# The negated maxima of the last attention: turned by transposes instead of products with the identity

**Profiler page.** The page is one execution under the profiler, slowest core; times in us unless marked ns, Lnnn a source line. Parts: engine busy times, 40 slices in busy tenths (PEclk is TensorE's granted clock), DMA queues, the critical chain, the costliest instruction groups (busy, mean ns, idle before and its releaser), DMA issues. The chain is left out here.

```text
span 2511.3 us, 52526 instructions
## 1 busy us (share of the span) xinstructions
PE 2316.9 (92%) x18239; PEld 2037.4 (81%) x18239; DVE 1314.5 (52%) x3930; ACT 874.3 (35%) x2136; POOL 510.2 (20%) x617
## 2 busy tenths in 40 slices
PE   9968999997993899998999899999798999999997
PEld 9957999996882799997888777777657898888986
DVE  3663333335996311113988745556477274472744
ACT  2411222223881233332333323344344343342530
POOL 1223232321442444431222110000021010010100
PEclk9979999998995899998999888999899999999999
DMA  3124546531111687762000000000002634527265
GB/s 119 29 55 134 159 143 180 150 86 43 49 33 39 203 241 216 216 193 59 20 15 6 1 14 8 7 7 7 13 14 64 191 89 112 165 59 200 78 163 156
DMA packets 234355, 234.60 MB, mean 93 GB/s; under 512 B 29672, under 2 KB 214846, under 8 KB 234078
## 3 DMA queue, kind: packets, MB, share of 16 engines
q1 hardware_dynamic: 220638, 203.56, 29.2%
q0 software_dynamic: 11328, 27.08, 3.3%
q10 hardware_dynamic: 2240, 1.99, 0.3%
HBM read 274.56 MB, written 35.25 MB: 123 GB/s over the span
## 5 line engine op out<-in xcount | busy, mean ns | idle before, releaser
L574 PE MATMUL f_pg<-f_vxT,f_w 128*128 128x128 f32 x2076 | 258.1, 279 | 5.5 <-DVE f_vxT L644 3.1
L574 PEld LDWEIGHTS f_pg<-f_vxT,f_w 128*128 128x128 f32 x2076 | 249.5, 195 | 10.9 <-DVE f_vxT L644 4.6
L586 PE MATMUL f_po<-f_wd,f_hid 128*128 128x192 f32 x1416 | 250.0, 326 | 1.2 <-DVE f_vout L670 0.7
L586 PEld LDWEIGHTS f_po<-f_wd,f_hid 128*128 128x128 f32 x1416 | 227.3, 190 | 2.0 <-issue 1.7
L546 POOL DMA_INDIRECT f_answers<-f_vout,f_to_row x118 | 116.5, 987 | 395.5 <-DVE f_vout L668 239.9
L655 DVE TENSOR_TENSOR f_hid<-f_silu,f_pg 128x128 f32<-128x128 f32 x330 | 80.4, 284 | 212.2 <-ACT f_silu L623 197.9
L623 ACT ACTIVATE f_silu<-f_pg 128x128 f32<-128x128 f32 x330 | 77.1, 276 | 287.8 <-PE f_pg L580 270.4
L628 ACT ACTIVATE f_hid<-f_pg,f_b 128x128 f32<-128x128 f32 x378 | 109.5, 368 | 178.2 <-PE f_pg L580 94.8
L644 DVE COPY f_vxT<-f_pt 128x256 f32<-128x256 f32 x118 | 49.7, 421 | 202.1 <-PE f_pt L566 200.0
L580 PE MATMUL f_pg<-f_vxT,f_wr 64*128 64x128 f32 x2076 | 148.8, 285 | 0.0
L2573 POOL TENSOR_TENSOR s_small<-s_small,s_half 128x2 f32<-128x2 f32 x64 | 44.3, 693 | 496.7 <-DVE s_small L2910 496.7
(11 more groups left out here) (414 smaller groups left out, 4845.6 us busy)
## 6 DMA issues: line engine op xcount, KB each, us to landing
f_wd<-in_L_ffn_W SPq DMA_DIRECT2D x63, 576.0 KB
f_wd<-in_L_ffn_WdT SPq DMA_DIRECT2D x55, 576.0 KB
f_w<-in_L_ffn_W SPq DMA_DIRECT2D x63, 384.0 KB
f_w<-in_L_ffn_WgT SPq DMA_DIRECT2D x55, 384.0 KB
f_w<-in_L_ffn_WuT SPq DMA_DIRECT2D x55, 384.0 KB
s_w<-in_w SPq DMA_DIRECT2D x64, 288.0 KB, 3.8
s_w<-in_w SPq DMA_DIRECT2D x64, 192.0 KB, 4.2
s_y<-s_y SPq DMA_DIRECT2D x128, 96.0 KB
```

The lines of the kernel that those rows point to most:

```text
L574: pe.matmul(pg[j][:, a * ROWS:(a + 1) * ROWS], lift[a][r][:, j * 128:j * 128 + 128], xT[r][:, 0, :], start=(a == 0), stop=False, skip_grou ...
L586: last = pe.matmul(po[:, 0:D], hid[r][:, j, :], wd[r][:, j, :], start=(at == 0), stop=(at == FC - 1))
```

**Timings so far.**

| | before |
|---|---|
| time, median of 3 runs | 2501.23 us (2499.91 to 2502.05) |
| span of the profiled execution (its only time) | 2511.3 us |
| TensorE products (PE) busy | 2316.9 us, 92% of the span |
| TensorE weight loads (PEld) busy | 2037.4 us, 81% |
| VectorE (DVE) busy | 1314.5 us, 52% |
| ScalarE (ACT) busy | 874.3 us, 35% |
| GpSimd (POOL) busy | 510.2 us, 20% |
| the last attention in the trace | about 1448 to 1808 us |

**Reference program.**

```python
def _L3_attn_ref(x, w_qkv, w_proj, b_proj):
    SCALE = HEAD_DIM ** (-0.5)                     # 12 heads of 16
    qkv = jnp.einsum('bnc,oc->bno', x, w_qkv)
    qkv = qkv.reshape(B, N, 3, H, D).transpose(2, 0, 3, 1, 4)
    q, k, v = (qkv[0], qkv[1], qkv[2])
    attn = jnp.einsum('bhnd,bhmd->bhnm', q, k) * jnp.float32(SCALE)
    attn = jax.nn.softmax(attn, axis=-1)
    out = jnp.einsum('bhnm,bhmd->bhnd', attn, v)
    out = out.transpose(0, 2, 1, 3).reshape(B, N, C)
    return jnp.einsum('bnc,oc->bno', out, w_proj) + b_proj
...
h = h + _L3_attn_ref(_layernorm(h, axis=-1), L3_attn_w_qkv, L3_attn_w_proj, L3_attn_b_proj)
```

**Patch.** The six products of `low` with the identity become six transposes of the same slices into the same places. A transpose names the same two operands in the same order.

```diff
@@ -1723,9 +1723,9 @@
                     pe.wait_ge(S["low"], n * ROUNDS + ROUNDS)
                     for g in range(GROUPS):
                         for t in range(2):
-                            last = pe.matmul(s_bank[:, g, t * H2:t * H2 + H2],
-                                             low[:, t, 4 * g:4 * g + 4, :].rearrange("p h e -> p (h e)"),
-                                             k.ident[0:H2, 0:H2], start=True, stop=True)
+                            last = pe.transpose(s_bank[:, g, t * H2:t * H2 + H2],
+                                                low[:, t, 4 * g:4 * g + 4, :].rearrange("p h e -> p (h e)"),
+                                                k.ident[0:H2, 0:H2])
                     last.then_inc(S["low_turned"], 1)
```

**After the run.** Run time went down by 0.86%.

| | before | after |
|---|---|---|
| time, median of 11 runs each | 2503.23 us (2498.43 to 2516.06) | 2483.23 us (2477.08 to 2525.73) |
| ratio, 95% interval | 1 | 0.9914 [0.9892, 0.9936] |
| span of the profiled execution | 2511.3 us | 2480.1 us |

The kernel became faster by 20 us in the medians, and by 0.9% (21 to 22 us) in the ratio. In a later comparison, on other runs, it was 0.9909 [0.9876, 0.9942].

The account below looks back on a forecast made before the run. TensorE was taken to pace the last attention, busy 19.63 us of a 20 us step; 0.71 us saved in each of 16 sequences makes 11.4 us, nearly all at the end, so 2490 us, range 2481 to 2497 us.

Parts of the forecast that it names:

- the size of a transpose: Last attention, turning the maxima: a transpose is one pass of 0.117 us, so six take 0.70 us instead of 1.41.
- the clock: Last attention: a shorter group brings two more half-clock stretches, adding 24 us, giving 2514 us; slower by over 0.2%: chance 0.08.
- a fall of the clock that no longer comes: Last attention: one fewer half-clock stretch would give 12 us more gain; no separate chance given.
- The step: Last attention: halved passes on pacing, in-order TensorE save 0.71 us a sequence, 11.4 us over 16, nearly all at the end.
- The wider weight load of 128 columns: New transposes load 128 columns, the measured ones 96, so 0.117 us is a close match, not exact; no size given.
- The end of the stage: Last attention: a few tenths of a us may be lost in waits at either end of the stage.
- VectorE's earlier start: Last attention: VectorE, adding turned maxima to queries, only gets them sooner; the work behind waits for TensorE; no separate gain.

**Why the prediction was right, and which term was too small.**

The prediction was 2490 us, in a range of 2481 to 2497. It came to 2483.23 us: 20 us saved by the medians, and 21 to 22 by the ratio of 0.9914, where 11 were forecast. The direction and the mechanism held; two terms were too small, the size of a transpose and the clock. That the time still fell into the range, 2 us above its lower end, is in part luck: no step of the sum gives a gain of this size, and the forecast's own price for a fall of the clock that no longer comes, 12 us on top of 11, would have given about 2478 us, below it.

**The main cause: TensorE makes half the passes, and shorter ones, in a stage that it paces.** The step said that a product is two passes and a transpose one, that TensorE is busy 19.63 of 20 us in a step and works in program order, and that what leaves it there leaves the end. It held. The group went from 12 passes in 1.41 us to 6 in 0.59, the steady step from 20.00 to 19.18 us, and from the first to the last of the 16 groups the stage took 285.5 us instead of 298.6 in traces where the clock stayed at 1.00: 13.1 us. With every transpose issued twice, 12 passes again, the group took 1.08 us and the step 19.68 us. So of the 0.82 us a step, 0.49 is the halved number of passes and 0.33 that a pass of a transpose is shorter than one of a product.

**The size of a transpose was the first term that missed.** The prediction took 0.117 us for each, the same as for a pass of a product (1.41 / 12), and so had the halved number alone. The 0.117 came from four transposes of another line, from their first start to the start of the next group, 0.47 us. That stretch includes what a group costs once, spread over only four: six of the new transposes held TensorE for 0.59 us and twelve for 1.08, so a further one takes 0.082 us and a group about 0.10 us once (an estimate); four would by this take 0.43. Six took 0.098 us each. So 0.82 us left each sequence instead of 0.71, and 13.1 instead of 11.4 in all. The wider weight load of 128 columns, for which the prediction called its match not exact, cost nothing: in the traces the transposes start 0.082 us apart behind the first of a group, those of the other line with 96 columns as well as the new ones, and the passes of the old products about 0.111.

**The clock was named, and put at nothing in the sum.** The prediction held it for the strongest danger that a shorter group lets the clock fall in more places, and added that a fall that no longer comes would give 12 us. In the first trace of the kernel before, the clock fell behind a wait of 1.47 us in the second step, and it cost 13.5 us; the kernel after had no such fall in two traces, and a second trace of the kernel before had none either. What it costs on average was measured by filling that wait with idle products: the kernel before became 0.55% faster in one comparison and 0.36% in another (6 to 10 us in medians), while the kernel after with fillers was at 2485.82 us, against 2483.23 and 2488.56 without. Over all runs the two kernels are 20.7 us apart in the mean without fillers and 14.5 with them, close to the passes alone. So the 7 to 8 us beyond 13.1 are most likely loss to the clock in that step, of which the kernel before had more; that is argued from means of runs, and not shown by traces.

Whether the fall itself is rarer after the change, and why, stays open. The wait is 1.47 us in both; one of two traces of the kernel before had the fall, none of two of the kernel after, and the one with transposes issued twice had it. A mean granted clock of 0.950 or less, as in the traces with the fall, came in 20 of 56 runs of the kernel before and in 4 of 18 of the kernel after, which are too few to tell the kernels apart. The Trainium skill says in "TensorE: Matmul & The Clock Gate", Part 1, that the chip's watch over TensorE's activity runs on its own and doesn't start over with a kernel. One program with and without the fall agrees with that; by that rule the place of the wait in time would matter, and no run here moved it on purpose.

**The end of the stage lost more than was allowed for.** The prediction put what either end loses in waits at a few tenths of a us. From the last group to the next stage's matrix work took 38.4 to 39.1 us in the three traces of the kernel after, with the wait filled or not, and 34.5 to 39.2 us in the four of the kernel before: 2.4 us more in the mean, with the granted clock well below 1.00 there (0.64 for 8 us of it in the first trace of the kernel after). That takes back a part of what the passes saved.

**The danger that transposes themselves lower the clock did not come in the steady steps.** There the granted clock was 1.00 with six transposes of the maxima a step, and also with twelve (219 instructions and 19.63 us busy in 20 us at 1.00). The same page of the Trainium skill, Part 4, says that transposes don't count as TensorE activity as products do and that full clock doesn't engage for them. In this stage they stand among many products, and no steady step here shows such a cost. Whether they have a part in the longer end of the stage is not shown; one trace of the kernel before, with products, had 39.2 us there too.

**VectorE's earlier start brought nothing of its own**, as forecast: its waits for the turned maxima fell from 32.4 us in the undisturbed trace of the kernel before to 19.3, 13.1 us in 16 waits, which is the passes again; behind the group the work waits for TensorE.

**What to carry to other kernels.**

A float32 product with the identity that only moves data cost two passes here where a transpose cost one, and its passes were longer too (0.111 us from start to start, against 0.082). In a stage like this one, where TensorE is busy 98% of the time and works in order, each pass saved (about 0.1 us here) arrives at the end, and the step length of a steady stretch, before and after, measures it better than the whole time does. Before a difference of half a per cent is put down to a change, the granted clock of the stage should be compared in more than one trace of the same program: one fall here was worth as much as the change.

**What the runs showed that was not expected.**

A wait of 1.47 us in a busy stage was followed by 30 us at 1.2 GHz, although TensorE was busy all through the slow stretch (20.00 of 20 us, 104 instructions instead of 214). It cost 13.5 us, nine times the wait. Of five traces with the wait two had this fall; 12 passes of idle products in the wait, which cost nothing there, were followed by no fall in three traces. Three traces could miss it by chance; that 20 of 56 runs of the kernel before had a mean clock of 0.950 or less, and 1 of 22 with the wait filled, says more.

The last steps lose to the clock too, and not the same in each trace. The last projection took 2.19 us in the second trace of the kernel before (granted clock 0.90 from 1788 to 1796) and almost twice that in the kernel after (0.64 from 1770 to 1778); these are timelines of the one and then of the other:

```profile
1789.39 2.19 PE L1718 MATMUL a_turns<-a_wp,a_oT 128*96 128x192 f32 x12 [3.17 <-DVE a_oT L1879]
...
1806.03 1.89 PE L2618 MATMUL s_bank<-s_combine 96*96 96x512 bf16 x8
```

```profile
1773.05 4.15 PE L1718 MATMUL a_turns<-a_wp,a_oT 128*96 128x192 f32 x12 [3.17 <-DVE a_oT L1879]
...
1792.83 1.89 PE L2618 MATMUL s_bank<-s_combine 96*96 96x512 bf16 x8
```

From there to the next stage it was 16.64 and 19.78 us. Why the clock falls there for longer in the kernel after, and in one trace of the kernel before, no run here shows.
